# Experts stage of an audio tower kernel: two pairs of up banks, gate bias on VectorE, second bias inside the down accumulation, a new order on every engine

### What is the reference?

```python
def _L0_ffn_ref(x, gate_w, gate_b, W1, b1, W2, b2):   # x: 32 x 375 x 64, 8 experts, hidden 128
    logits = xf @ gate_w + gate_b
    probs = jax.nn.softmax(logits, axis=-1)
    top2_vals, top2_idx = jax.lax.top_k(probs, 2)
    cw = zeros((N, 8)).at[arange(N)[:, None], top2_idx].add(top2_vals)
    def step(acc, params):
        w1, bb1, w2, bb2, we = params
        h = gelu(xf @ w1 + bb1)
        y = h @ w2 + bb2
        return acc + we[:, None] * y
    ...
h = h + _L0_ffn_ref(_layernorm(h), ...)
```

### Which lines change?

The gate bias is stored repeated over 125 partitions, copied once into a tile, and added to the logits by one VectorE instruction a sample. The up products use banks 1 to 4, the spread weights 5 and 6, the down accumulation and the finish bank 7; bank 0 holds the turned input, the logits and the turned weights in turn. The second bias becomes one product of 375 columns into the down accumulation. The products of a sample are spread over two rounds, the pipeline has four rounds of lag in place of three, and every engine has a new order. The bodies of choose (three thirds of the top-2 selection), keep and apply of the norm are unchanged. Long runs of removed lines, which the listing above has, are cut.

```diff
--- before.py
+++ after.py
@@ -173,7 +173,7 @@
     k.add("wposT", np.ascontiguousarray(posT))
     m = {n[len("L0_ffn_"):]: v for n, v in w.items() if n.startswith("L0_ffn_")}
     k.add("gate_w", m["gate_w"])
-    k.add("gate_b", m["gate_b"].reshape(1, NE))
+    k.add("gate_b", np.broadcast_to(m["gate_b"].reshape(1, NE), (TP, NE)))
     k.add("w1", m["W1"].reshape(NE // 2, 2, D, DE).transpose(1, 2, 0, 3).reshape(2 * D, NE // 2, DE))
     k.add("b1", m["b1"].T)
     k.add("w2", m["W2"].transpose(1, 0, 2))
@@ -1294,6 +1294,7 @@
         sb = lambda name, shape, dt=F32: ctx.enter_context(nc.sbuf_tensor("x_" + name, shape, dt))
         sem = lambda n: k.sem("x_" + n)
         norm = Norm(k, ctx, "xn_", slots=3, twice=True)
+        gate_b, biased = sb("gate_b", [TP, NT, NE]), sb("biased", [TP, NT, NE])
         top, shifted, prob = sb("top", [TP, NT]), sb("shifted", [TP, NT * NE]), sb("prob", [TP, NT * NE])
         total = sb("total", [TP, NT])
         ahead, same = sb("ahead", [TP, NT, NE, NE], BF16), sb("same", [TP, NT, NE, NE], BF16)
@@ -1308,148 +1309,186 @@
         y_kept, out_ready, added, own_dve = map(sem, ("y_kept", "out", "added", "own_dve"))
         own_x = [Tally(sem("own" + n)) for n in ("pe", "act", "pool")]
         cleared = sem("cleared")
+        UP, SPREAD, DOWN = (1, 2, 3, 4), (5, 6), 7
+        NP = NE // 2
+
+        def capped(value, most):
+
+            return min(value, most) if isinstance(value, int) else value
+
         block = ctx.enter_context(nc.Block())
 
         @block.tensor
         def _(pe):
             pe.wait_ge(cleared, 1)
 
-            def up(b, par, pair):
...
+            def turn_input(b, slot):
+                wait(pe, cw_kept, b - 1)
+                norm.turn(pe, b)
+
+            def gate(b, slot):
                 pe.wait_ge(norm.kept, b + 1)
-                wait(pe, shift_ready, b)
+                wait(pe, norm.kept, b + 1)
                 for it in range(NT):
-                    out = bank[0:TP, 1, it * NE:(it + 1) * NE]
-                    nc.tensor.matmul(out, norm.xT[0:D, par, it * TP:(it + 1) * TP], W("gate_w"), start=True,
-                                     stop=False, skip_group_check=True)
-                    last = nc.tensor.matmul(out, F("ones"), W("gate_b"), start=False, stop=True, skip_group_check=True)
+                    last = nc.tensor.matmul(bank[0:TP, 0, it * NE:(it + 1) * NE], norm.xT[0:D, slot, it * TP:(it + 1) * TP],
+                                            W("gate_w"), start=True, stop=True)
                 last.then_inc(logits, 1)
 
-            def turn_weights(b):
+            def turn_weights(b, slot):
                 pe.wait_ge(cw_ready, b + 1)
+                wait(pe, shift_ready, capped(b + 2, nb))
+                wait(pe, cw_kept, b)
                 for it in range(NT):
                     last = nc.tensor.matmul(bank[0:3 * NE, 0, it * TP:(it + 1) * TP], parts[:, it, :],
                                             B("ident_b")[0:TP, 0:TP], start=True, stop=True)
                 last.then_inc(cw_turned, 1)
 
-            def finish(b, par):
+            def up(b, slot, pair):
+
+                if pair == 0:
+                    pe.wait_ge(norm.kept, b + 1)
+                wait(pe, gelu_done, b * NE + 2 * pair - 2)
+                for half in range(2):
+                    rows = slice(half * D, (half + 1) * D)
+                    nc.tensor.matmul(bank[:, UP[(2 * pair + half) % 4], 0:S], W("w1")[rows, pair, :], norm.xT[rows, slot, :],
+                                     start=True, stop=True).then_inc(hid_ready, 1)
+
+            def spread_weights(b, slot, pair):
+
+                if pair == 0:
+                    pe.wait_ge(cw_kept, b + 1)
+                wait(pe, weighed, b * NE + 2 * pair)
+                for half in range(2):
+                    nc.tensor.matmul(bank[:, SPREAD[half], 0:S], B("pick_expert")[:, 2 * pair + half, :], partsT[:, slot, :],
+                                     start=True, stop=True).then_inc(spread, 1)
+
+            def go_down(b, slot, pair):
+
+                pe.wait_ge(weighed, b * NE + 2 * pair + 2)
+                if pair == 0:
+                    wait(pe, added, b)
+                for half in range(2):
+                    e, at = 2 * pair + half, D * half
+                    nc.tensor.matmul(bank[at:at + D, DOWN, 0:S], W("w2")[:, e, :], hidw[:, e % 4, :], start=pair == 0,
+                                     stop=pair == NP - 1, skip_group_check=True).then_inc(down, 1)
+                if pair == 0:
+                    nc.tensor.matmul(bank[0:D, DOWN, 0:S], W("b2")[0:3 * NE, :], partsTf[:, slot, :], start=False,
+                                     stop=False, skip_group_check=True)
+
+            def finish(b, slot):
                 pe.wait_ge(y_kept, b + 1)
-                wait(pe, added, b)
+                wait(pe, y_kept, b + 1)
                 for it in range(NT):
-                    cols = slice(it * TP, (it + 1) * TP)
-                    nc.tensor.matmul(bank[0:TP, 7, it * D:(it + 1) * D], yT[:, cols], F("two_halves"), start=True,
-                                     stop=False, skip_group_check=True)
-                    last = nc.tensor.matmul(bank[0:TP, 7, it * D:(it + 1) * D], partsTf[:, par, cols], W("b2"),
-                                            start=False, stop=True, skip_group_check=True)
+                    last = nc.tensor.matmul(bank[0:TP, DOWN, it * D:(it + 1) * D], yT[:, it * TP:(it + 1) * TP],
+                                            F("two_halves"), start=True, stop=True)
                 last.then_inc(out_ready, 1)
 
             def step(r, par):
-                b1, b2, b3 = r - 1, r - 2, r - 3
...
+                on, bs = [alive(r - i, nb) for i in range(4 + 1)], [r - i for i in range(4 + 1)]
+                s = [(par - i) % 3 for i in range(4 + 1)]
+                if on[4]:
+                    spread_weights(bs[4], s[4], 2)
+                    go_down(bs[4], s[4], 1)
+                if on[1]:
+                    turn_input(bs[1], s[1])
+                if on[4]:
+                    spread_weights(bs[4], s[4], 3)
+                if on[3]:
+                    up(bs[3], s[3], 0)
+                if on[4]:
+                    go_down(bs[4], s[4], 2)
+                if on[1]:
+                    gate(bs[1], s[1])
+                if on[3]:
+                    spread_weights(bs[3], s[3], 0)
+                if on[4]:
+                    go_down(bs[4], s[4], 3)
+                if on[3]:
+                    up(bs[3], s[3], 1)
+                    up(bs[3], s[3], 2)
+                if on[4]:
+                    finish(bs[4], s[4])
+                if on[3]:
+                    spread_weights(bs[3], s[3], 1)
+                if on[2]:
+                    turn_weights(bs[2], s[2])
+                if on[3]:
+                    up(bs[3], s[3], 3)
+                    go_down(bs[3], s[3], 0)
+
+            rounds(pe, step, 4, own_x[0], nb, 3)
 
         @block.scalar
         def _(act):
-            def gelu(b, e):
-                n = b * NE + e
-                act.wait_ge(hid_ready, n + 1)
-                wait(act, weighed, n - 3)
-                nc.scalar.activation(hid[:, e % 4, :], bank[:, 2 + e % 2, 0:S], ACT.Gelu,
+            def keep_input(b, slot):
+                norm.keep(act, b, slot, [(hid_ready, (b - 2) * NE), (logits, b - 2)])
+
+            def gelu(b, slot, e):
+                act.wait_ge(hid_ready, b * NE + e + 1)
+                wait(act, weighed, b * NE + e - 3)
+                nc.scalar.activation(hid[:, e % 4, :], bank[:, UP[e % 4], 0:S], ACT.Gelu,
                                      bias=W("b1")[:, e:e + 1]).then_inc(gelu_done, 1)
 
-            def keep_weights(b, par):
+            def keep_weights(b, slot):
                 act.wait_ge(cw_turned, b + 1)
-                wait(act, spread, (b - 2) * NE)
-                nc.scalar.copy(partsT[0:3 * NE, par, :], bank[0:3 * NE, 0, 0:S])
-                wait(act, out_ready, b - 2)
-                nc.scalar.copy(partsTf[:, par, :], bank[0:3 * NE, 0, 0:S]).then_inc(cw_kept, 1)
+                wait(act, down, (b - 2) * NE)
+                nc.scalar.copy(partsT[0:3 * NE, slot, :], bank[0:3 * NE, 0, 0:S])
+                nc.scalar.copy(partsTf[:, slot, :], bank[0:3 * NE, 0, 0:S]).then_inc(cw_kept, 1)
+
+            def keep_sum(b, slot):
+                act.wait_ge(down, (b + 1) * NE)
+                wait(act, out_ready, b)
+                nc.scalar.copy(yT[:], bank[:, DOWN, 0:S]).then_inc(y_kept, 1)
 
             def step(r, par):
-                b1, b2 = r - 1, r - 2
...
+                on, bs = [alive(r - i, nb) for i in range(4 + 1)], [r - i for i in range(4 + 1)]
+                s = [(par - i) % 3 for i in range(4 + 1)]
+                if on[4]:
+                    gelu(bs[4], s[4], 5)
+                    gelu(bs[4], s[4], 6)
+                    gelu(bs[4], s[4], 7)
+                if on[1]:
```

(119 more changed lines are left out.)

### Where does the old version spend its time?

How to read it: one execution, slowest core, us unless ns; L and a number is a source line. 1 busy time by engine, 2 the same in 40 slices (tenths; PEclk the granted TensorE clock), 3 DMA queues, 4 the chain that set the end, 5 groups by cost and what they waited for, 6 DMA issues and landing times. The chain is left out here.

```text
span 3587.3 us, 81697 instructions
## 1 busy us (share of the span) xinstructions
PE 3172.0 (88%) x25296; PEld 2248.0 (63%) x25296; DVE 2644.8 (74%) x7733; ACT 1822.9 (51%) x4488; POOL 1287.2 (36%) x1356
## 2 busy tenths in 40 slices
PE   0599999999999789889899994799999999999995
PEld 0488888888888344444677773566666666666663
DVE  5788888888886455555788883478788778787883
ACT  0255555555555243434566661355555555555553
POOL 0344444444442233332000001245454445445542
PEclk9999999999999698989788885799899899899996
DMA  4100000000000000000000000434334433344330
GB/s 132 33 21 21 20 13 20 20 20 15 18 14 2 1 1 0 0 0 0 1 0 0 0 0 13 66 66 70 56 61 70 62 58 56 63 69 63 56 56 4
DMA packets 114148, 111.08 MB, mean 31 GB/s; under 512 B 67960, under 2 KB 105336, under 8 KB 113432
## 3 DMA queue, kind: packets, MB, share of 16 engines
q1 hardware_dynamic: 112792, 106.85, 16.7%
q10 hardware_dynamic: 1024, 0.39, 0.0%
HBM read 76.01 MB, written 30.82 MB: 30 GB/s over the span
## 5 line engine op out<-in xcount | busy, mean ns | idle before, releaser
L2617 DVE TENSOR_REDUCE qe_top<-psum 125x1 f32<-125x375 f32 (+2 forms) x896 | 501.2, 597 | 236.1 <-PE psum L2151 234.0
L2427 ACT ACTIVATE qe_E<-psum 125x375 f32<-125x375 f32 (+1 forms) x896 | 457.6, 531 | 273.6 <-PE psum L2151 245.0
L2151 PE MATMUL psum<-bconst 125*125 125x125 bf16 (+2 forms) x1792 | 486.8, 272 | 0.0
L611 PE MATMUL psum<-Q,K 96*125 96x125 f32 (+3 forms) x2304 | 403.6, 311 | 0.5 <-ACT E L822 0.4
L2162 PE MATMUL psum<-qe_K,qe_Q 96*125 96x375 bf16 (+2 forms) x1536 | 328.3, 297 | 63.0 <-DMA qe_K<-query_key_parts 34.7
L611 PEld LDWEIGHTS psum<-Q,K 96*125 96x125 f32 (+1 forms) x2304 | 333.8, 189 | 24.2 <-issue 1.1
L2174 PE MATMUL psum<-qe_Q,qe_K 97*125 97x375 bf16 (+2 forms) x1536 | 333.1, 296 | 3.1 <-ACT qe_E L2427 2.6
L1161 POOL TENSOR_TENSOR Q<-rot 64x375 f32<-64x375 f32 (+1 forms) x256 | 305.8, 1214 | 73.4 <-DVE rot L962 61.4
L822 ACT ACTIVATE E<-psum 125x500 f32<-125x500 f32 x384 | 226.2, 589 | 168.7 <-PE psum L631 165.5
L2162 PEld LDWEIGHTS psum<-qe_K,qe_Q 96*125 96x125 bf16 x1536 | 180.1, 146 | 169.6 <-DVE qe_top L2617 76.7
L1436 DVE TENSOR_TENSOR x_hidden_w<-psum,x_hidden 128x375 f32<-128x375 f32 x256 | 137.1, 547 | 182.0 <-ACT x_hidden L1399 139.1
(11 more groups left out here) (353 smaller groups left out, 7383.0 us busy)
## 6 DMA issues: line engine op xcount, KB each, us to landing
qe_Q<-query_key_parts SPq DMA_DIRECT2D x192, 187.5 KB, 6.1
query_key_parts<-qe_parts SPq DMA_DIRECT2D x32, 843.8 KB, 3.6
s_row<-scores SPq DMA_DIRECT2D x32, 366.2 KB
qe_K<-query_key_parts SPq DMA_DIRECT2D x192, 46.9 KB, 6.6
x_chunks<-x SPq DMA_DIRECT2D x8, 750.0 KB
x_tokens<-x SPq DMA_DIRECT2D x32, 187.5 KB
out<-qe_hout SPq DMA_DIRECT2D x32, 93.8 KB
weights<-weights_in SPq DMA_DIRECT2D x1, 2395.5 KB, 9.2
```

What stands on the lines that cost most here:

```text
L611: nc.tensor.matmul(out[:, first * TP:(first + n) * TP].rearrange("p (o q) -> p o q", o=n), t.K[0:rows(h), par, h, jt * TP:(jt + 1) * TP], ...
L2151: return nc.tensor.matmul(out, B("ident_b")[0:TP, 0:TP], rhs, start=False, stop=True, skip_group_check=True)
L2427: nc.scalar.activation(E[:, e % 2, a:a + width], bank[0:TP, 4 + n % 2, 0:width], ACT.Exp).then_inc(e_done, 1)
L2617: nc.vector.tensor_reduce(dst, src, AX, ALU.max).then_inc(m_read, 1)
```

### What were the times without the change?

| | |
|---|---|
| median of 3 runs | 3606.61 us (3601.63 to 3633.82) |
| profiled execution | 3589.18 us, span 3587.3 us |
| experts stage, first to last weighing (VectorE) | 1203.6 to 1704.7 us |
| TensorE busy from 1203 to 1707 us | 450.46 us of 504 |
| VectorE, ScalarE, GpSimd busy there | 283.09, 201.37, 156.48 us |
| granted TensorE clock in its quarters | 0.83, 0.90, 0.91, 0.92 |

### What was expected?

TensorE was taken to bound the experts stage: 42 us for products plus 35 for idle time, less 7 for lag, took 70 us off 3606.6, or 3537 us, 8 times in 10 within 3505 to 3570.

### Did it help?

The kernel now needs 4.1% less time.

The changed kernel takes 3462.1 us (median of 4 runs, 3452.31 to 3478.15), against 3604.12 us before (3581.32 to 3633.82 in 4 runs). The ratio is 0.9588, with a 95% interval of 0.9545 to 0.9632: 4.1% faster, twice as much as forecast and outside the range of 3505 to 3570 us.

The account below looks back on a forecast made before the run.

Parts of the forecast that it names:

- Where the time is: Experts stage: TensorE is busiest, 450.46 of 504 us, so time falls only if it gets less work or idles less.
- The term of the removed products: Experts stage: three gate-bias products (0.93 us) and three b2 (1.05) go, one (0.65) comes; net 1.3 us a sample, 42 us.
- The term of the idle time: Experts stage: a second pair of up banks lets up products run ahead of the gelus, saving 35 of 53.5 us idle.
- The reason given for holding back: Experts stage: VectorE, with 9 us of work and one more sum per 13 to 14 us, follows closely; some waits stay.
- The extra round of lag: Experts stage pipeline: one more round of lag costs about 7 us to fill and drain.
- The clock, left as a margin: Experts stage: granted clock is 0.83 to 0.92; fewer waits may give back a little, with no us counted.

### Why was the prediction too small?

**Main cause.** The change made the kernel faster (3604 to 3462 us, where about 3537 was forecast) because the experts stage went from 501.1 to 340.9 us, by two things at once. First, TensorE's round of one sample became shorter: in rounds at full clock it took 14.63 us before and 10.80 after, 3.83 us for each of 32 samples, about 120 us. Second, the granted clock of that stage, 0.89 before, stayed at 1.00 after the first rounds, worth the remaining 40 us or so. The later stages gave back 37 us in the profiled pair. The forecast took 77 us out of the stage, for products and idle time, and 160.2 went. The 83 us between are the clock (about 40), the idle time (16), the products (12) and some 14 that no term had.

**Where the time is: right.** The forecast said that TensorE sets the time of the stage, that its work and the idle time before the up products are what can go, and that VectorE would stay below it. After the change TensorE is busy for 338.90 of 340 us. With one pair of banks for the up products put back, and nothing else, 80.5 us of waits for the gelu return before the up products and the kernel takes 3567 us: the second pair is worth 105 of the 142 us, and the new order with the new products keeps the rest.

**The term of the removed products, forecast at 42 us: too small.** These are the three bias products of the gate (which makes the logits) and the three b2 products of the finish (which turns the sum), less the one long b2 product that came instead. They were priced by what the removed ones took, 0.31 us each in the gate and 0.35 in the finish. But the ones that stayed got quicker too. Alternating with a bias product, a gate product started 0.31 us after the one before and a finish product 0.36; among their own kind these are 0.25 and 0.23 us. Gate and finish went from 1.86 and 2.04 us to 0.75 and 0.70, and the new b2 product costs 0.77: 1.68 us a sample, 54 us. Putting the gate bias back as products in the changed kernel lengthened a full-clock round from 10.80 to 11.91 us, just these 1.11 us. Putting both old sets of products back lengthened it to 12.58 us, 1.78 more, near the 1.68 read from the starts. Why alternation costs this was not tried: the two kinds differ in the size of the contraction, and the second also adds into the columns that the first has just written. That a weight load of one row costs as much as one of 64 the trace of before shows (193 and 194 ns). The Trainium skill, "TensorE: Matmul & The Clock Gate", section "LDWEIGHTS (loading the stationary operand)", says the same, that its time goes by columns and not by the contraction dimension; the trace agrees.

**The term of the idle time, forecast at 35 of 53.5 us: too small.** It all went, save 1.1 us. Another 0.2 us a sample came from the order itself: two up pairs in a row take 1.46 us from start to start, where one alone takes 0.84; that is about half of the 14 us that no term had. The reason given for holding back, VectorE close behind TensorE, did not come true: VectorE was busy for 274.5 of the 340 us, and its order fitted.

**The extra round of lag, forecast at 7 us: not seen.** The first weighing came at 1206.1 us against 1203.6, and from the last one to the first exponential of the next stage went 17.5 us against 18.8.

**The clock, left as a margin: the step that failed.** The forecast put the fall of the clock to idle waits and gave it no number. It had also read an up pair of 1.62 us as slow because of the wait before it. But behind the same wait of 1.50 us at full clock (1516.10 us in the trace of before) such a pair took 0.90: the 1.62 are the clock of 0.50. The clock is worth 40 us here, and it ties the parts together, so that they do not add up:

- With only the new products, in the old order, the kernel took 3666 us, 66 slower. In the stage TensorE was busy for 448.4 us, as long as in the kernel before (448.7), which has 54 us more work in it; the clock was 0.78 in place of 0.89, and idle time grew by 33 us.
- With only the new order, banks and lag, and the old products, it took 3607 us, no faster. Rounds at full clock took 12.58 us, 2.05 less than before, but the mean was 15.0, at clock 0.79.
- With both, 10.80 us, and the clock never fell after the first rounds.

At full clock the round went from 14.63 to 12.58 us by order and banks, and from there to 10.80 by the products. Whether the products would give as much at full clock in the old order isn't shown, as no round of that kernel kept it.

**Nor is idle time what makes the clock fall, not alone.** The kernel before has both kinds of fall within one round. The first stands at the end of a wait, the second behind the gate, with TensorE busy throughout (busy time, number of records, clock):

```profile
1450.00:1453.70 3.70, 2.20 (x15) 1.00 0.00 0
1453.70:1457.10 3.40, 3.40 (x10) 0.50 0.00 0
1457.10:1460.50 3.40, 3.40 (x22) 1.00 0.00 0
1460.50:1463.90 3.40, 3.40 (x13) 0.50 0.00 0
```

Of its 22 falls in the stage 8 stand at such a wait and 14 behind the gate. Six unused products in the place of the wait made the stage 16 us shorter: the falls at the wait went, and 15 behind the gate stayed. With the new products in the old order the gate is short, and all 20 falls stand at waits. The changed kernel has neither such waits nor long runs of small products, and no fall after its first rounds. These are readings of one profiled execution of each kernel.

With the new order and the old products TensorE was busy for 480.2 of 480.5 us, and its clock was 0.79. In one round it ran at 0.50 from about a microsecond behind the gate and again behind the finish, both runs of products of 8 or 64 columns, for 3 us each time; in 14 of 31 rounds it fell once behind the gate, for 10.2 us. But five rounds with the same small products kept 1.00, so they alone do not decide it. With four products of 375 columns added behind them, for nobody, the stage fell from 480.5 to 457.1 us and the clock rose to 0.89, in one profiled execution each; the totals of the two kernels overlap. In the old order with the new products the six unused products did nothing for the stage (535.0 against 533.4 us): they filled one of its waits, and the clock fell at the others. So waits and small products both have a part in it, and which mixture keeps the clock up is open. The Trainium skill, "TensorE: Matmul & The Clock Gate", section "HAM oscillation — how this bites in real kernels", tells the loss as one of idle gaps of TensorE. The stage with no idle time at clock 0.79 differs from that, and the measurement decides.

**What stays open.** The query experts stage, whose code no run here changed, took 1229 to 1288 us in one profiled execution of each kernel, at clock 0.94 to 0.90. The changed kernel has 1277.7 us there and the one before 1249.9. Repeated executions of one kernel also lie tens of microseconds apart (3565.68 to 3623.03 us in 25 runs of the kernel before), so whether the change itself causes that is not settled, nor what does. It is large enough to hide an effect: the new products alone cost 32 us in their stage and the rest of their 66 elsewhere. Nor was the second pair of banks tried in the old order, or the new order without the fourth round of lag, so their shares are known only together.

### What carries over to other kernels?

A stage bound by TensorE is priced in rounds at full clock and in clock, separately. Where TensorE never waited, removed products gave back what their starts said (1.11 us for 1.11, 1.78 for 1.68). The clock did not follow the parts: the new products alone made the kernel 66 us slower, the new order with its banks and lag alone changed nothing, and both together gave 142 us. A small product cost more here than its own row, since its neighbours were slower beside it (0.31 us against 0.25 from start to start); take the distance between starts and compare it with a run of one kind. And compare the stage that was changed, not only the total: here an unchanged stage behind it differed by up to 59 us between profiled executions.

### What did the runs show of the hardware that was not expected?

- The granted clock fell to 0.50 in stretches of 3 to 10 us in a stage in which TensorE was busy throughout (480.2 of 480.5 us), behind runs of small products. In the kernel before, 14 of 22 falls stood behind the gate's six small products with no wait near, and 8 at waits of 1.50 us.
- More work can take less time: 19 us less for the kernel before with six unused products a sample (ratio 0.9908 to 0.9989), and 23 us less in the stage of the new order and old products with four, in one profiled execution each.
- fp32 products of 64 or 8 columns started 0.23 to 0.25 us apart in a run of one kind, and 0.31 to 0.36 us apart where two kinds with different contraction sizes took turns, the second adding to what the first had written.
